# Perceiver layer on eight cores: a reordered opening, and the causal linear attention computed by halves of the features

### What does this kernel compute?

```python
x = x + xattn(layernorm(x), ctx, ctx)      # x 32x32x256, ctx 32x257x256; 16 heads of 64, biases
x = x + linear_attn(layernorm(x))          # 16 heads of 16, causal
x = x + moe(layernorm(x))                  # 8 experts, top 2, 352 wide, and a shared one of 704

def linear_attn(x):                        # phi(z) = softplus(z) + 1e-6
    q, k, v = phi(x @ Wq.T), phi(x @ Wk.T), x @ Wv.T      # by heads
    # step t: kv += k_t v_t^T ; z += k_t ; out_t = (q_t kv) / (q_t z + 1e-6)
    return out @ Wo.T
```

### What was edited?

In the opening: one multiplication with a matrix of ones spreads the last rows of two batch elements (a zeroed 128x512 tile with one filled row) in place of four with a selector; those of the other two come by broadcasting loads. The query weights are loaded and used by halves of the input features. All four `fold` calls run one after another, with the bias products and the first scores behind them. In the linear attention: projections, softplus and scores go by halves of the features; softplus is log(1 + exp(min(z, 40))), followed by a maximum with z; each query half is copied twice, once for even and once for odd heads; and a score matmul takes 32 rows (two heads), 64 columns, with the four row groups in four banks. The counts of `keep_warm` change.

```diff
-WARM = {"start": 4, "norm": 8, "features": 7, "mask": 1, "halves": 1, "divide": 3, "copy": 2, "center": 4}
-
-QX_BY = {"vector": ((0, 4), (4, 8)), "scalar": ((7, 8), (2, 4)), "pool": ((4, 7), (0, 2))}
-
-QX_COUNT = {"vector": (1, 2), "scalar": (1, 3), "pool": (1, 2)}
+WARM = {"start": 4, "spread": 1, "norm": 8, "features": 3, "mask": 1, "divide": 2, "copy": 2, "center": 4}
+
+SOFT_CAP = 40.0
...
-        LAST_BANK = (4, 5)
-        Q_BANK = (1, 2)
+        LAST_BANK = 1
+        Q_BANK = (4, 0)
         FOLD_BANK = (((4, 5), (6, 7)), ((1, 2), (3, 0)))
-        QB_BANK = 0
+        QB_BANK = 7
         S_BANK = 4
         PT_BANK, U_BANK = (1, 2), (3, 0)
         ATT_BANK = ((4, 5), (6, 7))
-        O_BANK, LIN_BANK, V_BANK = 1, (6, 3), 7
-        SC_BANK, PV_BANK, Y_BANK = (0, 2), (1, 4), 3
+        O_BANK, LIN_BANK, V_BANK = 1, (6, 7), 5
+        SC_BANK, PV_BANK, Y_BANK = 0, (4, 5), 6
         ROWS_BANK = ((0, 3), (2, 5), (4, 5))
-        OT_BANK, LOG_BANK, DOWN_BANK = (5, 0), 7, 6
+        OT_BANK, LOG_BANK, DOWN_BANK = (7, 0), 7, 6
...
+        last_pad = at(PROBS, "last_pad", [P, 2 * D])
...
-            sp.dma_start(wq[:], a["wqT"]).then_inc(ld["wq"], 16)
-            sp.dma_start(bq_sb[:], a["bq"]).then_inc(ld["bq"], 16)
-            for i in range(2):
+            for kc in range(KC):
+                sp.dma_start(wq[:, kc], a["wqT"][:, kc]).then_inc(wq_ld[kc], 16)
...
+            def spread_last(b):
+                sp.dma_start(cn_last[:, b], a["ctx"][b, NK - 1].partition_broadcast(P)).then_inc(cn_ld[b], 16)
+
+            load_wk(0)
             load_ct(0)
+            load_wk(1)
+            sp.dma_start(bk_sb[:], a["bk"]).then_inc(ld["bk"], 16)
             load_ct(1)
             load_cn(0)
             load_ct(2)
             load_cn(1)
+            load_ct(3)
             load_cn(2)
-            load_ct(3)
+            spread_last(2)
             load_cn(3)
+            spread_last(3)
...
-            act.dma_start(last_rows[:], a["ctx"][:, NK - 1, :]).then_inc(ld["last"], 16)
+            act.wait_ge(pad_clear, 1)
+            act.dma_start(last_pad[0:1, :].rearrange("o (b d) -> o b d", d=D),
+                          a["ctx"][0:2, NK - 1, :].rearrange("(o b) d -> o b d", o=1)).then_inc(ld["last"], 16)
+            act.dma_start(bq_sb[:], a["bq"]).then_inc(ld["bq"], 16)
...
             guess(0)
+            act.wait_ge(last_made, 1)
+            copy(cn_last[:, 0:2, :], ps[:, LAST_BANK, :].rearrange("p (b d) -> p b d", d=D)).then_inc(last_copied, 1)
             copy_rowsT(0)
...
-            exp(0, 0)
-            exp(0, 1)
             fold_copies(1, 1)
-            exp(0, 2)
-            exp(0, 3)
+            exps(0)
...
...
+            for et in range(KC):
+                rest = ps[:, LIN_BANK[et], 2 * P:4 * P]
+                act.wait_ge(capped, et + 1)
+                nc.scalar.activation(rest, rest, ACT.Exp).then_inc(soft_exp, 1)
+                act.wait_ge(soft_exp, et + 1)
+                nc.scalar.activation(soft[:, et, :], rest, ACT.Ln, bias=1.0).then_inc(soft_log, 1)
             act.wait_ge(v_made, 1)
             act.wait_ge(masks, PADS)
             copy(vaug[:, :, 0:LD], ps[:, V_BANK, 0:D].rearrange("p (h e) -> p h e", e=LD)).then_inc(v_ready, 1)
+            act.wait_ge(q_soft, 2)
+            act.wait_ge(parity_ready, 1)
+            for j in range(2):
+                nc.scalar.activation(qp[:, 1, j, :], ps[:, LIN_BANK[1], 2 * P:3 * P], ACT.Identity,
+                                     scale=parity[:, j:j + 1]).then_inc(qp_ready["scalar"], 1)
...
+            V.memset(last_pad[:], 0.0).then_inc(pad_clear, 1)
...
-                V.tensor_copy(qb[:], ps[:, QB_BANK, P:P + NB * QT].rearrange("p (b t) -> p b t", t=QT)
-                              ).then_inc(qb_ready, 1)
+                made = ps[:, QB_BANK, P:P + NB * QT].rearrange("p (b t) -> p b t", t=QT)
+                st.link(V.tensor_scalar(qbs[:], made, SCALE, None, ALU.mult))
+                V.scalar_tensor_tensor(qb_left[:], made, -SCALE, qbs[:], ALU.mult, ALU.add).then_inc(qb_ready, 1)
                 dve.wait_ge(qb_ready, 2)
-                st.link(V.tensor_scalar(qbs[:], qb[:], SCALE, None, ALU.mult))
-                st.link(V.scalar_tensor_tensor(qb_left[:], qb[:], -SCALE, qbs[:], ALU.mult, ALU.add))
...
             fold_low(0, 0, 0)
             fold_low(0, 0, 1)
+            fold_low(0, 1, 0)
+            fold_low(0, 1, 1)
+            fold_low(1, 0, 0)
             dve.wait_ge(qb_made, 1)
             V.tensor_copy(qb_heads[:], ps[:, QB_BANK, 0:P]).then_inc(qb_ready, 1)
-            fold_low(0, 1, 0)
-            fold_low(0, 1, 1)
+            fold_low(1, 0, 1)
+            top_score(0, 0)
+            fold_low(1, 1, 0)
+            top_score(0, 1)
             query_bias()
-            maximum(0, 0)
-            fold_low(1, 0, 0)
-            maximum(0, 1)
-            fold_low(1, 0, 1)
+            exp_bias(0, 0, 2)
+            fold_low(1, 1, 1)
+            top_score(0, 2)
+            exp_bias(0, 2, 1)
             normalize(0, 0)
             normalize(0, 1)
-            maximum(0, 2)
-            fold_low(1, 1, 0)
-            maximum(0, 3)
-            fold_low(1, 1, 1)
+            top_score(0, 3)
+            exp_bias(0, 3, 1)
             normalize(0, 2)
             normalize(0, 3)
             for b in range(NB):
-                for k in range(KT):
-                    probs_low(b, k)
-                    if b + 1 < NB:
-                        maxima(b + 1, k)
+                if b == 0:
+                    maxima(1, 0)
+                probs_low(b, 0)
+                if 0 < b < NB - 1:
+                    maxima(b + 1, 0)
+                probs_low(b, 1)
                 if b + 1 < NB:
+                    maxima(b + 1, 1)
                     for t in range(QT):
...
...
+            def cap(et):
+
+                dve.wait_ge(lin_made, et + 1)
+                V.tensor_scalar(ps[:, LIN_BANK[et], 2 * P:4 * P], ps[:, LIN_BANK[et], 0:2 * P], SOFT_CAP, None, ALU.min
+                                ).then_inc(capped, 1)
+
+            def features(et):
+
+                dve.wait_ge(soft_log, et + 1)
+                z = ps[:, LIN_BANK[et], 0:2 * P]
+                V.scalar_tensor_tensor(kf[:, et, :], soft[:, et, P:2 * P], EPS, z[:, P:2 * P],
+                                       ALU.add, ALU.max).then_inc(kf_ready, 1)
+                V.scalar_tensor_tensor(ps[:, LIN_BANK[et], 2 * P:3 * P], soft[:, et, 0:P], EPS, z[:, 0:P],
+                                       ALU.add, ALU.max).then_inc(q_soft, 1)
+
+            def masked(et):
+                dve.wait_ge(masks, ALL_MASKS)
                 dve.wait_ge(sc_made, et + 1)
-                V.tensor_tensor(am[:, et], ps[:, SC_BANK[et], 0:D].rearrange("p (h t) -> p h t", t=T),
-                                causal[:, None, :].broadcast_to([P, LH // KC, T]), ALU.mult).then_inc(am_ready, 1)
+                V.tensor_tensor(am[:, et].rearrange("p (r j) t -> p r j t", j=2),
+                                ps[:, SC_BANK:SC_BANK + 4, 2 * T * et:2 * T * et + 2 * T
+                                   ].rearrange("p r (j t) -> p r j t", t=T),
+                                causal[:, None, None, :].broadcast_to([P, 4, 2, T]), ALU.mult).then_inc(am_ready, 1)
+
+            cap(0)
+            cap(1)
+            features(0)
+            dve.wait_ge(parity_ready, 1)
+            dve.wait_ge(q_soft, 1)
+            V.tensor_tensor(qp[:, 0], ps[:, LIN_BANK[0], None, 2 * P:3 * P].broadcast_to([P, 2, P]),
+                            parity[:, :, None].broadcast_to([P, 2, P]), ALU.mult).then_inc(qp_ready["vector"], 1)
+            features(1)
+            masked(0)
+            masked(1)
...
-            pe.wait_ge(masks, SELECT)
+            pe.wait_ge(masks, IDENT)
             keep_warm(WARM["start"], 3)
+            pe.wait_ge(masks, ONES)
             pe.wait_ge(ld["last"], 16)
-            for i in range(2):
-                for b in (2 * i, 2 * i + 1):
-                    ins = mm(ps[:, LAST_BANK[i], (b - 2 * i) * D:(b - 2 * i + 1) * D], sel4[:, b, :], last_rows[:],
-                             start=True, stop=True)
-                ins.then_inc(last_made, 1)
+            mm(ps[:, LAST_BANK, :], ones[:], last_pad[:], start=True, stop=True).then_inc(last_made, 1)
+            keep_warm(WARM["spread"], 3)
             transpose_rows(ROWS_BANK[0], xn, xn_ready, 0, xT_made)
 
             pe.wait_ge(xT_ready["scalar"], 1)
             pe.wait_ge(xT_ready["vector"], 1)
-            pe.wait_ge(ld["wq"], 16)
-            for i in range(2):
-                for j in range(4):
-                    w = slice((4 * i + j) * P, (4 * i + j + 1) * P)
-                    for kc in range(KC):
-                        ins = mm(ps[:, Q_BANK[i], j * P:(j + 1) * P], wq[:, kc, w], xT[:, kc, :],
-                                 start=kc == 0, stop=kc == KC - 1)
-                ins.then_inc(q_made, 1)
+            pe.wait_ge(last_copied, 1)
```

(168 more changed lines are left out.)

40 lines of the change are left out of this document (5 added, 35 removed).

### What does the profiler show before the change?

One profiled execution on the slowest core, in us unless ns is written; L12 is line 12 of the kernel. 1 busy time (PEld: TensorE's weight loads), 2 busy tenths in 40 slices (PEclk: granted clock), 3 DMA queues, 4 the chain that ended last, 5 costly groups with the idle time before them and its releaser, 6 DMA issues.

```text
span 116.2 us, 2431 instructions; the slowest of 8 cores (114.5 to 116.2 us)
## 1 busy us (share of the span) xinstructions
PE 104.9 (90%) x938; PEld 92.8 (80%) x938; DVE 58.7 (50%) x163; ACT 62.4 (54%) x141; POOL 78.3 (67%) x76
## 2 busy tenths in 40 slices
PE   0998999968789999999999796999999999999990
PEld 0867998856667989888788683878989999999980
DVE  0601227867696877961114487457973444223431
ACT  4104009453364769897921299472738687664520
POOL 6500169999006979398999038999705999999800
PEclk9999999999999999999999999999999999999999
DMA  2999999999994000730199999930000850000001
GB/s 61 144 252 248 340 280 255 331 340 266 353 350 175 16 3 3 254 158 0 51 289 263 327 282 301 378 152 0 6 0 0 292 205 0 6 0 0 0 0 48
DMA packets 4853, 18.66 MB, mean 161 GB/s; under 512 B 997, under 2 KB 2282, under 8 KB 3178
## 3 DMA queue, kind: packets, MB, share of 16 engines
q1 hardware_dynamic: 4834, 18.51, 51.1%
q10 hardware_dynamic: 8, 0.00, 0.0%
HBM read 18.38 MB, written 0.13 MB: 159 GB/s over the span
## 4 chain that ended last, share of the span: by engine, by line
PE 70%; DVE 22%; issue 2%; ACT 2%; POOL 1%; POOLq 0%
PE ps L957 6%; PE ps L990 6%; PE ps L959 5%; PE ps L958 5%; PE ps L1238 4%; PE ps L1243 4%; PE ps L1237 4%; PE ps L1037 4%; PE ps L1077 4%; PE ps L965 3%; PE ps L978 3%; PE ps L1148 3%; DVE pr L786 3%; PE ps L1253 3%; PE ps L1091 3%; PE ps L1009 3%
## 5 line engine op out<-in xcount | busy, mean ns | idle before, releaser
L495 POOL TENSOR_TENSOR fw_l<-fw_raw,fw_h 128x768 fp32r<-128x768 f32 (+2 forms) x30 | 50.1, 1704 | 7.5 <-ACT fw_h L524 7.5
L524 ACT ACTIVATE fw_h<-fw_raw 128x768 fp32r<-128x768 f32 (+2 forms) x30 | 21.9, 791 | 0.0
L1237 PE MATMUL ps<-fw_h,x_h 128*128 128x384 f32 (+1 forms) x38 | 13.4, 354 | 0.2 <-ACT x_h L524 0.2
L931 DVE TENSOR_TENSOR hT_l<-ps,hT_h 128x384 fp32r<-128x384 f32 (+1 forms) x10 | 5.3, 530 | 16.3 <-ACT hT_h L524 16.2
L1238 PE MATMUL ps<-fw_l,x_h 128*128 128x384 f32 (+1 forms) x38 | 12.7, 335 | 0.0
L965 PE MATMUL ps<-ident 128*128 128x128 f32 x60 | 9.2, 301 | 2.9 <-POOL sel L438 2.9
L965 PEld LDWEIGHTS ps<-ident 128*128 128x128 f32 x60 | 8.5, 211 | 3.6 <-POOL sel L438 2.9
L566 ACT ACTIVATE ps<-ps,mx 128x257 f32<-128x257 f32 x16 | 7.1, 445 | 7.3 <-DVE mx L777 4.5
L667 ACT ACTIVATE sg<-ps,lnt 128x384 f32<-128x384 f32 (+1 forms) x10 | 5.4, 554 | 8.0 <-PE ps L1243 6.2
L1243 PE MATMUL ps<-fw_h,x_l 128*128 128x384 f32 (+1 forms) x38 | 9.7, 337 | 0.0
L461 POOL TENSOR_TENSOR cn_h<-cn,zero 128x512 fp32r<-128x512 f32 x4 | 4.2, 1038 | 7.5 <-PE ps L959 7.3
(11 more groups left out here) (154 smaller groups left out, 252.0 us busy)
## 6 DMA issues: line engine op xcount, KB each, us to landing
fw_raw<-in_ffn SPq DMA_DIRECT2D x9, 1152.0 KB, 12.7
ct<-in_ctxT SPq DMA_DIRECT2D x4, 258.0 KB, 10.5
wq<-in_wqT SPq DMA_DIRECT2D x1, 1024.0 KB, 8.1
wk<-in_wk SPq DMA_DIRECT2D x2, 512.0 KB, 10.0
cn<-in_ctx SPq DMA_DIRECT2D x4, 256.0 KB, 10.8
wv<-in_wvT SPq DMA_DIRECT2D x1, 1024.0 KB, 15.9
wo<-in_woT SPq DMA_DIRECT2D x1, 1024.0 KB, 19.7
lw<-in_lwT SPq DMA_DIRECT2D x1, 1024.0 KB, 22.2
```

The costliest lines, as they stand in the source:

```text
L495: nc.gpsimd.tensor_tensor(fw_l[s][:, w], fw_raw[s][:, w], f32(fw_h[s][:, w]), ALU.subtract).then_inc(fw_low, 1)
L524: return nc.scalar.activation(dst, src, ACT.Identity)
L1237: mm(dst, x3_h[:, kc, :], weights(fw_h, kc), start=kc == 0, stop=False)
```

### What were the times without the change?

| | before |
|---|---|
| runs, us | 126.3, 117.86, 117.95 (median 117.95) |
| profiled execution, us | 117.9 |
| its span, slowest core, us | 116.2 (cores 114.5 to 116.2) |
| PE, DVE, ACT, POOL busy, us | 104.9, 58.7, 62.4, 78.3 |
| chain that ended last, by engine | PE 70%, DVE 22%, issue 2%, ACT 2%, POOL 1% |
| granted TensorE clock | 1.0 on seven cores, 0.999 on one |

### What was predicted before the run?

Where the change acts, one serial chain from engine to engine (TensorE, VectorE, then the linear attention) was taken to bound the kernel. Gains of 3 + 1 + 2.1 = 6.1 us gave 111.9 us, range 109.6 to 114.4.

### Did it help?

New time over old: 1.0869, so slower.

| | before | after | after, measured once more |
|---|---|---|---|
| time, us | 117.91 | 128.06 (127.97 to 128.24, 4 runs) | 119.87 (119.38 the fastest) |
| ratio to before, 95% interval | | 1.0869 (1.084 to 1.0897) | 1.0152 (1.0108 to 1.0196) |
| spans of the cores, us | 114.5 to 116.2 | 114.0 to 126.0 | 115.0 to 117.7 |

In all four runs behind the 128.06 at least one pair of cores ran TensorE at a granted clock of 0.82 to 0.85, a disturbance that several kernels here, the one before too, met now and then, so the change's own size is the third column's. The changed kernel is slower in both, by 8.7% and by 1.5%, where 111.9 us was forecast.

What follows compares the result with a forecast made beforehand.

Steps and rivals of the forecast that it cites:

- 3 us in the start of the opening: Opening, up to the last query product: the queries would end near 13.2 us, 3 us gained.
- 1 us in the folds and the first batch's softmax: VectorE's stretch up to 30.07 us: uninterrupted folds, three fewer small steps and an uninterrupted exponential queue give perhaps 1 us.
- 2.1 us in the linear attention: Linear attention, first projection to statistics: 9.7 us in place of 11.84, 2.1 us gained.
- The queries then begin near 7.5: Opening: earlier warm-up and two wider instructions for eight selector ones let the queries begin near 7.5 us, not 9.76.
- The warm-ups moved up: Start of the opening: without the wait for a selector at 2.93 us, the warm-up can start about 1 us sooner.
- Queries at the fast pace because it comes earlier: Query products in the opening: TensorE's fast pace may come earlier too, worth 0.5 to 1 us.
- The opening in all: Opening with folds and first softmax: 3 us from the queries' earlier end and 1 us behind it, 4 us forecast.
- The linear attention from its first projection up to its output rows: Linear attention by overlapped halves: features near 4.4 us behind the first projection, second half's scores near 5.8, output rows near 8.
- 1.7 us as now to the statistics: End of the linear attention: from output rows to statistics it would take 1.7 us, unchanged.
- The way to the other side: Fewer idle products halve TensorE's pace in the attention, first expert chunks run slowly, late weights hold the opening: 120.5 us; slower: 0.04.
- GpSimd and the loads have slack enough: Whole kernel: GpSimd and the loads would follow the faster chain, with no time set aside for them.

### Why was the prediction wrong?

The forecast was 111.9 us, from 3 us in the start of the opening, 1 us in the folds and the first batch's softmax, and 2.1 us in the linear attention, with nothing given back. The kernel took 128.06 us, 8.7% over before.

**Main cause of the measured time.** Two things add up. Measured again in six more executions, the changed kernel took 119.87 us, 1.5% over before. The other 8.2 us of the 128.06 were a granted TensorE clock of 0.81 from 21 us on, in pairs of cores; in the same profiled execution the cores without it ended at 114.0 to 117.4 us, those with it at 120.4 to 126.0. The changed kernel had it in six of ten executions, four of the first four and two of the six later ones. It also came in two of ten with only the new opening, in one of four with TensorE made to pause between the folds, and, at 0.85 to 0.92 in mean, in seven of the eleven executions of the kernel before that ran beside the repetition. So it is not shown to be the change's doing. What makes it come is open. The change's own loss is one stop: in the linear attention TensorE stands idle for 3.6 to 4.1 us and then works at 0.50 of its clock, so that the 1.73 us from the output rows to the next statistics become 7.29 us.

**Why TensorE stops.** It gets to the edge of a block of its instruction stream before the next block is there. These findings carry it:

- The idle time has no releaser, in front of products that wait for nothing.
- It begins behind matmul instruction 720 in the changed kernel and with the attention alone (720 or 721), and behind 592 where 11 warm-up products were taken out: with weight loads and semaphore instructions, exactly 256 TensorE instructions earlier.
- It ends 2.2 to 3.0 us (median 2.4) after a 16 KB packet of an instruction queue, in all 49 stops of the seven profiled executions that have them.
- In the kernel before, the 720th came at 79.3 to 80.9 us, more than 4 us behind a packet at 73.5 to 76.2, and nothing stopped. With 32 small instructions added to that kernel, one core came there 1.0 us behind the packet and stopped too, for 0.86 us, with the old attention.
- With 2.3 MB of expert weights held back until the attention's end, the packet came 0.7 to 1.1 us after the 592nd instruction instead of 3.9 to 4.4, the stop shrank to 0.5 to 1.0 us, and the kernel took 116.30 us.

The change brings the stop by making the stretch fast: instructions 592 to 720 are nearly all numerators on small tiles, and take 2.3 us (67.2 to 69.5) where the kernel before took 8.2 us for the same count (72.7 to 80.9). With the loads out of the way TensorE went on 3.1 to 3.6 us after the 592nd: that is more than 2.3 us, hence the remainder. That the packet is TensorE's own is inferred, as the profile names no engine for it: in the kernel before that queue carries seven packets in the whole span, one behind each 256th instruction of TensorE (core 2: instructions at 18.3, 33.4, 50.8, 59.2, 72.6, 80.7 and 98.9 us, packets at 22.1, 36.0, 51.2, 63.2, 76.2, 82.0 and 101.6).

The Trainium skill ("Runtime: NRT & Kernel Launch", section "Instruction fetch mechanics") says that streams are brought in 16 KiB blocks of 256 instructions while the current block runs, and calls the cost of an edge mostly hidden. The stops 256 instructions apart and the packet of 16 KB agree with the first; the second did not hold for this stretch, which cost 5.56 us.

**Point by point.**

- "The queries then begin near 7.5" (the products of the query projection, 9.76 before): wrong, and the first step that failed. They began at 10.2 to 13.3 us. The warm-ups moved up as forecast, but the load of the last rows now waits for the tile to be zeroed and is issued at 1.50 us instead of 0.81, behind the query weights' first load (1.24). The forecast put this wait at nothing without giving a reason; there was none before. The product that needs the rows started at 6.9 to 10.0 us. With the load issued first, in the kernel that has the opening alone, the time fell from 117.22 to 114.37 us.
- Queries at the fast pace because it comes earlier, worth 0.5 to 1 us: the sign came out, the reason is not shown. They took 4.44 us in the repeated run's slowest core against 6.41, but began 3.5 us later. With the load of the rows issued first they began at 8.74 us and took 6.29 again (slowest core).
- 1 us in the folds and the first softmax: somewhat low. From the first fold to the first low part of the probabilities it took 13.3 us (17.79 to 31.11) against 15.0 (16.11 to 31.11), a gain of 1.7.
- The opening in all: 0.7 us gained alone (117.22 us) where 4 us were forecast. The late rows are most of the missing 3.3 us: loading them first gave back 2.85.
- The linear attention from its first projection up to its output rows: 8 us forecast, 7.52 measured (10.11 before), a gain of 2.59 us. This step held.
- From the output rows "1.7 us as now to the statistics": the second step that failed, and the larger one, by 5.56 us. It treated the stretch behind the output rows as untouched by the change. The new attention alone, with the opening of before, took 122.13 us, 3.6% over before.
- The way to the other side was put as fewer idle products, then half pace and late weights, 120.5 us. That this lies near the 119.87 is luck: half pace did come, but with the stop and not for want of idle products, as with 11 warm-up products fewer the kernel took 117.60 us.
- "GpSimd and the loads have slack enough": from the statistics to the end it took 38.48 us against 39.16, so nothing was lost there; what had no slack was the instruction stream behind those loads.

No kernel has both mended. If the 2.85 us of the rows' load came on top of the 116.30 us with the weights held back, it would take some 113.5 us, an estimate from the two runs.

### What carries over to other kernels?

When a change replaces a few large matmuls by many small ones, count the instructions as well as the time: a stretch of 256 TensorE instructions (128 matmuls with their weight loads) that took 2.3 us stopped at its end for 0.5 to 1.0 us even with the large loads held back, and for 3.6 to 4.1 us with megabytes of weights in flight; one that took 3.0 us passed without a stop on the seven cores where the packet came 0.4 to 1.1 us after its start, and stopped on the one where it came 1.9 us after. An idle stretch with no releaser at the same instruction count on all cores is the mark. A small load on the critical path belongs ahead of the large ones: 0.7 us later at the issue made the product that needs it 3.3 to 6.1 us later here, core by core. And a first profile with pairs of cores at a lower clock should be measured again before it is explained.

### What did the runs show of the hardware that was not expected?

- The stop on a block edge, as above: idle 3.6 to 4.1 us with loads in flight in the changed kernel measured again, 4.7 to 5.8 us with the attention alone, 0.5 to 1.0 us without those loads.
- Behind a stop of 3.82 us the granted clock was 0.50 for about 3.4 us (core 2), while it still showed 0.99 in the stop itself.
- Matmuls of one column did not come cheap: 32 instructions of 128x1 took 3.63 us (113 ns each), and behind them the granted clock was 0.50 on seven of eight cores, so that the 16 projection instructions took up to 3.75 us instead of 2.07.
- The granted clock of 0.81 took two cores at a time (2 and 3, with 0 and 1 of the same die at 0.985), from about 21 us to the end but for the half clock behind the stop.
